# Two attention layers and two expert layers: first queries prepared inside the projection, lower part of the experts' products on GpSimd, chunks written out

## What was changed

In the setup the position table goes to DRAM as 16 rows first, and the 128-fold copy is made from these rows; projection 0 no longer waits for it, and attention 2 waits for both transfers. In the projection GpSimd prepares the first pair's first four tiles of each half (`EARLY` = 8 query tiles are through by then) into `split`, which now lives across both phases. In attention the first `prepare` is gone, the second operands of the first queries are made ahead of `prepare(0, 1)`, and in layer 2 the power of the other eight columns follows the null scores. In the experts the remainder `hid_l` is made by GpSimd, `hidden(0)` of a chunk runs before the last accumulation of the chunk before it, and the loop over pairs of chunks (which turns once) is written out.

```diff
-HEADS_AT, TEMPS_AT, PHASE_AT, QB_AT, LATE_AT = 0, 86 * KB + 512, 96 * KB, 159 * KB, 175 * KB
+HEADS_AT, TEMPS_AT, PHASE_AT, TABLE_AT, QB_AT, LATE_AT = 0, 86 * KB + 512, 96 * KB, 154 * KB, 159 * KB, 175 * KB
...
 # setup_phase, sync
-            sp.dma_start(bias_table[:, :, :], table[:, :].unsqueeze(1).to_broadcast([HEADS, P, POS])).then_inc(keep["table_stored"], 16)
+            sp.dma_start(table_rows[:, :], table[:, :]).then_inc(keep["table_stored"], 16)
+            sp.wait_ge(keep["table_stored"], 16)
+            sp.dma_start(bias_table[:, :, :], table_rows[:, :].unsqueeze(1).to_broadcast([HEADS, P, POS])).then_inc(keep["table_stored"], 16)
...
 # project_phase
-        @block.sync
-        def _(sp):
-            sp.wait_ge(keep["table_stored"], 16)
+        EARLY = 8
+        early_cuts = [(slice(2 * i, 2 * i + 4), slice(2 * at, 2 * at + 4)) for i, at in ((0, 0), (6, 2))]
...
             if cosine:
                 pool.wait_ge(cleared, 4)
+                pool.wait_ge(var_ready, norms + asked - 1)
+                nc.gpsimd.tensor_tensor(krs[:, :], kss[:, :], half[:, 0:TILES], ALU.pow).then_inc(rstd_ready, 1)
+            pool.wait_ge(cleared, 4)
+            link = Chain(pool, keep["pool_did"])
+            qh = q_sb[:, 0, :].rearrange("p (h n d) -> p h n d", h=2, d=DH)
+            split = big["split"]
+            parts = [(qh[:, :, n, :], to) for n, to in early_cuts]
+            if cosine:
+                rq = big["pair_rq"]
                 pool.wait_ge(var_ready, norms + asked)
-                nc.gpsimd.tensor_tensor(krs[:, :], kss[:, :], half[:, 0:TILES], ALU.pow).then_inc(rstd_ready, 1)
+                for n, to in early_cuts:
+                    last = nc.gpsimd.tensor_tensor(rq[:, :, n], big["rq"][:, 0:2, n], half[:, 0:8].rearrange("p (h n) -> p h n", h=2), ALU.pow)
+                last.then_inc(rstd_ready, 1)
+                pool.wait_ge(rstd_ready, norms + asked)
+                pool.wait_ge(q_read, EARLY + 2)
+                for n, to in early_cuts:
+                    last = nc.gpsimd.tensor_tensor(first_q[:, :, to, :], qh[:, :, n, :],
+                                                   rq[:, :, n].unsqueeze(3).to_broadcast([P, 2, 4, DH]), ALU.mult)
+                link.then(last)
+                parts = [(first_q[:, :, :, :], slice(0, QTILES))]
+            pool.wait_ge(q_read, EARLY + 2)
+            for src, to in parts:
+                last = nc.gpsimd.tensor_copy(split[:, :, to, 0:DH], src)
+            link.then(last)
+            for src, to in parts:
+                last = nc.gpsimd.tensor_tensor(split[:, :, to, DH:P], src, split[:, :, to, 0:DH].bitcast(F32), ALU.subtract)
+            link.did(last)
...
 # project_phase, vector: the floor under the query norms in two parts
                 query_norms(k)
+                if cosine and k == EARLY - 1:
+                    floor_norms(EARLY, [n for n, to in early_cuts]).then_inc(var_ready, 1)
...
 # attend_phase, sync
             if cosine:
-                sp.wait_ge(keep["table_stored"], 16)
+                sp.wait_ge(keep["table_stored"], 32)
...
 # attend_phase, gpsimd
-            prepare(0, 0)
+            pool.sem_inc(split_ready, 1)
+            pool.sem_inc(pool_did, steps)
             nulls(0, 0)
-            nulls(0, 1)
+            if cosine:
+                nc.gpsimd.tensor_tensor(rq[:, :, 4:12], big["rq"][:, 0:2, 4:12],
+                                        keep["minus_half"][:, 0:16].rearrange("p (h n) -> p h n", h=2), ALU.pow).then_inc(pool_did, 1)
             cut_bias(0, 0)
-            pool.wait_ge(t_ready, NE + PRE)
-            prepare(0, 1)
             second_operand(3)
             second_operand(0)
+            pool.wait_ge(t_ready, NE + PRE)
+            prepare(0, 1, cosine)
+            nulls(0, 1)
...
 # tail_phase (experts)
-            with eng.Fori(0, NCHUNK // 2 - 1) as pair:
-                c0 = pair * 2
-                for j in range(2):
-                    body(c0 + j, j, False)
-            body(NCHUNK - 2, 0, False)
-            body(NCHUNK - 1, 1, True)
+            for c in range(NCHUNK):
+                body(c, c % 2, c == NCHUNK - 1)
...
 # gpsimd
-            chunks_loop(pool, lambda c, j, last: None if last else split_x(c + 1, 1 - j, last))
...
+            def low_part(c, u):
+                pool.wait_ge(hid_h_ready, c * UNITS + u + 1)
+                hold(pool, keep["held"])
+                nc.gpsimd.tensor_tensor(hid_l[u % 2][:, :], hid[u % 2][:, :], hid_h[u % 2][:, :].bitcast(F32), ALU.subtract).then_inc(hid_l_ready, 1)
+
+            def body(c, j, last):
+                for u in range(UNITS):
+                    low_part(c, u)
+                    if u == TURN + KC + 1 and not last:
+                        split_x(c + 1, 1 - j, last)
+                    if last and ahead_too:
+                        ahead_of_projection(u)
...
 # vector: hidden
-                dve.wait_ge(hid_h_ready, at + 1)
-                nc.vector.tensor_tensor(hid_l[j][:, :], hid[j][:, :], hid_h[j][:, :].bitcast(F32), ALU.subtract).then_inc(hid_l_ready, 1)
...
+            def finish(c, j):
+                add_up(c, j, UNITS - 1)
+                if out is not None:
+                    dve.wait_ge(y_read, c * VALUES + VALUES + 1)
+                    dve.sem_inc(x_ready, 1)
+
             def body(c, j, last):
                 for u in range(UNITS):
                     hidden(c, u)
+                    if u == 0 and c > 0:
+                        finish(c - 1, 1 - j)
                     if u >= NS:
                         add_up(c, j, u - 1)
...
-                add_up(c, j, UNITS - 1)
-                if out is not None:
-                    dve.wait_ge(y_read, c * VALUES + VALUES + 1)
-                    dve.sem_inc(x_ready, 1)
+                if last:
+                    finish(c, j)
```

More of the change, by code:

```diff
@@ L186, in scale_weights, with setup_phase @@
     link.then(nc.vector.tensor_reduce(wkv[:, c, KV:KV + HEADS], heads(prod[:, :]), AX.X, ALU.add))
-def setup_phase(nc, a, keep, bias_table, ahead):
+def setup_phase(nc, a, keep, bias_table, table_rows, ahead):
     with ExitStack() as stack:
@@ L427, in project_phase @@
         kss, krs = core.sb("kss", [P, TILES]), core.sb("krs", [P, TILES])
-        assert core.at <= QB_AT
+        first_q = core.sb("first_q", [P, 2, QTILES, DH]) if cosine else None
+        assert core.at <= TABLE_AT
         qb = big["qb"]
@@ L433, in project_phase @@
         var_ready, rstd_ready = keep["var_ready"], keep["rstd_ready"].sem
-        asked = (known < TILES) + cosine
+        asked = (known < TILES) + 2 * cosine
         norms = keep["rstd_ready"].expect(asked) - asked
@@ L492, in query_norms, with floor_norms @@
                                             ALU.add).then_inc(sq_read, 1)
+            def floor_norms(seen, cuts):
+                dve.wait_ge(sq_read, seen + 2)
+                for n in cuts:
+                    last = nc.vector.tensor_scalar(big["rq"][:, :, n], big["rq"][:, :, n], NORM_EPS2, None, ALU.max)
+                return last
             k_raw = kv[:, :, 0:DH]
@@ L506, in keys_split @@
                 if cosine:
-                    dve.wait_ge(rstd_ready, norms + asked)
+                    dve.wait_ge(rstd_ready, norms + asked - 1)
                     link.then(nc.vector.tensor_tensor(kf[:, :, :], kf[:, :, :], krs[:, :].unsqueeze(2).to_broadcast([P, TILES, DH]), ALU.mult))
@@ L568, in _ @@
             if cosine:
-                dve.wait_ge(sq_read, TILES + 2)
-                link.then(nc.vector.tensor_scalar(big["rq"][:, :, :], big["rq"][:, :, :], NORM_EPS2, None, ALU.max))
+                floor_norms(TILES, (slice(4, 12),))
             dve.wait_ge(link.sem, link.n)
@@ L689, in attend_phase @@
     with ExitStack() as stack:
-        core = Core(nc, stack, f"attend{l}", TEMPS_AT)
-        split = core.sb("split", [P, 2, QTILES, P], F32R)
+        core = Core(nc, stack, f"attend{l}", big["temps_at"])
+        split, rq = big["split"], big["pair_rq"]
         qa = [core.sb(f"qa{j}", [P, TOKENS], F32R) for j in range(2)]
@@ L702, in attend_phase @@
             WIDTHS = (SEQ, 6 * P)
-            qf, rq = core.sb("qf", [P, 2, QTILES, DH]), core.sb("rq", [P, 2, NQ])
+            qf = core.sb("qf", [P, 2, QTILES, DH])
             bias = [keep["square"][:, :].rearrange("p (a k) -> p a k", a=2), core.sb("bias1", [P, 2, WIDTHS[1]])]
@@ L865, in _, with prepare @@
             steps = 3 if cosine else 2
-            def prepare(c, f):
+            def prepare(c, f, powered=False):
                 qh = q_sb[:, bass.ds(c, 1), :].rearrange("p o (h n d) -> p (o h) n d", h=2, d=DH)
@@ L877, in prepare @@
                                                 ALU.pow).then_inc(pool_did, 1)
-                    else:
+                    elif not powered:
                         pool.sem_inc(pool_did, 1)
@@ L1356, in rstds, with ahead_of_projection @@
```

(20 more changed lines are left out.)

## The computation

```
# layers 0 and 2: attention with 16 heads of 64, one shared k and v, causal, one null key
xn = layernorm(x); q = xn @ Wq; k, v = split(xn @ Wkv)
if layer == 0: q = q * 64 ** -0.5;   bias = given array (16, 1024, 1024)
if layer == 2: q = q / |q|; k = k / |k|; scores * 8; bias = small MLP of (i - j)   # one row of 2047 per head
out = softmax(q @ [null_k, k].T + bias) @ [null_v, v]
x = x + layernorm(out @ Wo)

# layers 1 and 3: 8 experts of width 128, top 2, and a shared one of width 256 (two more units)
y = sum over the 2 chosen experts of  weight * ((leaky(x @ gate_e) * (x @ up_e)) @ down_e)
p = (leaky(x @ sh_gate) * (x @ sh_up)) @ sh_down
x = x + y + p
```

## Where the time went without the edit

| what | before |
|---|---|
| time, median of 3 runs | 1868.68 us (1867.57 to 1869.18) |
| the profiled execution: its time, its span | 1874.2 us, 1872.4 us |
| TensorE matmuls busy | 1622.7 us (87%) |
| VectorE busy | 1170.8 us (63%) |
| ScalarE busy | 889.8 us (48%) |
| GpSimd busy | 482.3 us (26%) |
| granted TensorE clock, mean | 0.956 |
| position table: issue, and us to landing | 70.98 us, 95.6 us for 9216 KB |
| load of x, us to landing | 11.8 us for 2048 KB |
| VectorE's remainder of the experts (line 1454), one of 128 x 512 | 0.69 us median, 80 of them; idle before it 63.8 us in all, until ScalarE's upper part |
| GpSimd's remainder of the queries (line 898), one of 128 x 512 | 1.28 us median |
| load of a first bias of layer 0, us to landing | 6.2 us for 1024 KB |
| GpSimd's mask on the bias's diagonals (line 942), its two parts | 1.41 us |
| GpSimd's second operand of four tiles (lines 931, 932) | 0.60 and 0.61 us |
| GpSimd's pow of 128 x 32 (line 875) | 5.43 us |

### Its profile

The page is one execution under the profiler, slowest core; times in us unless marked ns, Lnnn a source line. Parts: engine busy times, 40 slices in busy tenths (PEclk is TensorE's granted clock), DMA queues, the critical chain, the costliest instruction groups (busy, mean ns, idle before and its releaser), DMA issues. The chain is left out here.

```text
span 1872.4 us, 35723 instructions
## 1 busy us (share of the span) xinstructions
PE 1622.7 (87%) x12252; PEld 1325.2 (71%) x12252; DVE 1170.8 (63%) x2734; ACT 889.8 (48%) x1944; POOL 482.3 (26%) x467
## 2 busy tenths in 40 slices
PE   2594999999999998889869679999999999888898
PEld 2342877887778777777755368887888787777776
DVE  5721666666666625777877356666666664557776
ACT  1222666666666622322213356666666664222222
POOL 1302334333333211300002243444434430120000
PEclk9796999999999998999988889999999999989999
DMA  3497233233333320000000101111111112200000
GB/s 92 47 101 130 82 95 94 93 95 91 96 89 97 90 81 28 28 1 1 1 1 1 39 23 37 56 44 52 40 51 45 51 40 60 74 0 12 12 9 15
DMA packets 53164, 98.00 MB, mean 52 GB/s; under 512 B 5826, under 2 KB 32082, under 8 KB 53076
## 3 DMA queue, kind: packets, MB, share of 16 engines
q1 hardware_dynamic: 53076, 96.84, 20.1%
HBM read 85.03 MB, written 11.80 MB: 52 GB/s over the span
## 5 line engine op out<-in xcount | busy, mean ns | idle before, releaser
L1192 DVE CUSTOM_DVE_ANT_0 attend_sim<-attend_s,attend_bias,attend_ns 128x384 f32<-128x384 f32 (+7 forms) x384 | 312.1, 813 | 258.4 <-PE attend_s L1006 181.5
L1129 ACT ACTIVATE attend_sim<-attend_sim,attend_nmax 128x1024 f32<-128x1024 f32 (+7 forms) x512 | 395.3, 774 | 49.6 <-DVE attend_nmax L1192 40.9
L1013 PE MATMUL attend_t<-keep_ident,attend_sim 128*128 128x128 f32 x2304 | 343.5, 276 | 26.1 <-ACT attend_sim L1129 22.6
L1013 PEld LDWEIGHTS attend_t<-keep_ident,attend_sim 128*128 128x128 f32 x2304 | 267.5, 141 | 91.9 <-ACT attend_sim L1129 63.9
L1124 ACT ACTIVATE attend_pt<-attend_t 128x512 f32<-128x512 f32 (+3 forms) x384 | 188.0, 490 | 265.3 <-PE attend_t L1013 263.2
L1006 PE MATMUL attend_s<-layer_ka,attend_qa 128*128 128x512 f32 (+2 forms) x768 | 274.3, 411 | 35.8 <-DVE attend_nmax L1192 22.7
L1047 PE MATMUL attend_o<-attend_pt,layer_v 128*64 128x128 f32 x4608 | 281.3, 276 | 7.9 <-DVE attend_pt L1170 6.2
L1047 PEld LDWEIGHTS attend_o<-attend_pt,layer_v 128*64 128x64 f32 x4608 | 251.4, 137 | 30.7 <-issue 30.7
L1006 PE MATMUL attend_s<-layer_kb,layer_qb 128*128 128x512 f32 (+2 forms) x768 | 227.2, 350 | 0.0
L1170 DVE COPY attend_pt<-attend_t 128x512 f32<-128x512 f32 (+3 forms) x384 | 211.6, 551 | 4.3 <-PE attend_t L1013 3.1
L1006 PEld LDWEIGHTS attend_s<-layer_ka,attend_qa 128*128 128x128 f32 x768 | 126.1, 191 | 79.2 <-DVE attend_nmax L1192 42.3
(11 more groups left out here) (223 smaller groups left out, 2528.8 us busy)
## 6 DMA issues: line engine op xcount, KB each, us to landing
attend_rows<-scratch SPq DMA_DIRECT2D x32, 512.0 KB
bias_table<-early_table SPq DMA_DIRECT2D x1, 9216.0 KB, 95.6
attend_bias<-in_fside_16xSxS SPq DMA_DIRECT2D x8, 1024.0 KB, 6.2
keep_square<-bias_table SPq DMA_DIRECT2D x8, 1024.0 KB, 5.0
attend_bias<-in_fside_16xSxS SPq DMA_DIRECT2D x8, 896.0 KB, 5.2
attend_bias<-in_fside_16xSxS SPq DMA_DIRECT2D x8, 768.0 KB, 6.1
attend_bias<-bias_table SPq DMA_DIRECT2D x8, 768.0 KB, 4.3
attend_bias<-in_fside_16xSxS SPq DMA_DIRECT2D x8, 640.0 KB, 4.4
```

The source lines that it names most:

```text
L1013: last = nc.tensor.transpose(t_ps[slot_of(g)][:, u * P:(u + 1) * P], sim[m % RING][:, (first + u) * P:(first + u + 1) * P], ident[:, :])
L1129: nc.scalar.activation(sim[m % RING][:, 0:width], sim[m % RING][:, 0:width], ACT.Exp, bias=nmax[:, t:t + 1], scale=-1.0, accum_out=rsum[:, ...
L1192: nc.vector.tensor_tensor_reduce(sim[m % RING][:, 0:width], s_ps[short][:, 0:width], tile, -1.0, ns0[:, t:t + 1], ALU.add, ALU.min, nmax[: ...
```

## A guess before measuring

TensorE standing still at each attention layer's start and VectorE pacing the experts were taken as the bounds; 17 (layer 0) + 15 (layer 2) + 43 (experts) = 75 us less gave 1794 us, range 1778 to 1813.

## Timing with the edit

Faster: a run takes 3.6% less time than it did.

The changed kernel takes 1801.24 us (median of 4 runs, 1797.98 to 1803.15) against 1868.93 us in the same comparison; the ratio is 0.9637, with a 95% interval of 0.962 to 0.9654. That is 67.7 us less. The two profiled executions differ by more, 72.2 us of span (1872.4 against 1800.2): the one of before lies 5 us above its median.

What follows compares the result with a forecast made beforehand.

Steps and rivals of the forecast that it cites:

- VectorE loses 0.69 us of subtraction and the 0.7 us wait ahead of it.: Experts, each unit: VectorE, which sets the pace, sheds 0.69 us of work and 0.7 us of waiting.
- 5.5 us for each of six chunks, and 10 for the two last ones: Experts: six chunks save 5.5 us each, 33, and the two last ones 10, most of it in layer 1.
- the 46 forecast: Experts: a chunk of ten units, 42 us on TensorE, takes about 46 with turns and logits, against 52.4.
- The boundary gap: Experts, between chunks: the 2.3 us gap goes, as the next chunk's first unit precedes the last accumulation.
- GpSimd's time in a steady unit: Experts: GpSimd's subtraction, 1.28 us, fits into the 4.2 us a unit costs TensorE.
- First score near 162, so 17 us less: Start of attention 0: without the table wait and with early preparation, first score near 162 instead of 179.1 us.
- The condition for it, the table's copy off the queue in time: Layer 0: the table's copy from DRAM, estimated at 55 us, must leave the queue by 153 us, ahead of bias loads.
- 15 us less: Start of attention 2: first score near 1071 us instead of 1086.5, saving 15 us.
- The power on half the columns: Start of attention 2: this power, an estimated 2.7 us, stays ahead of the first score.
- The way to a slower kernel: Experts: GpSimd's subtraction takes 5 us, costing 24 more; with layer 0's gain lost, near 1878 us; slower 0.02.
- The loop: Experts: dropping the loop is worth nothing, as it turns once.

## Afterwards

### Why the prediction came out as it did

The forecast was 1794 us (1778 to 1813), 75 us less; measured were 1801.24 us, 67.7 us less, and 72.2 between the profiled executions. The direction and the places were right. One term, the start of attention 0, was too large, and the reason behind the largest, the experts, was only half right.

**The main cause: VectorE's order in the experts, 36.8 of the 67.7 us.** Before, VectorE stood still 0.70 us or more in every unit for ScalarE's upper part, with the weighted sum waiting behind it, and at every chunk boundary the next chunk's first product waited behind the last sum. The timeline of the kernel before, from the second chunk of layer 3 into the third:

```profile
1763.68 0.69 DVE L1452 TENSOR_TENSOR moe_hid<-moe_up,moe_leaky 128x512 f32<-128x512 f32 x1
...
1765.07 0.69 DVE L1454 TENSOR_TENSOR moe_hid_l<-moe_hid,moe_hid_h 128x512 fp32r<-128x512 f32 x1 [0.70 <-ACT moe_hid_h L1576]
...
1765.68 1.65 DVE L1467 SCALAR_TENSOR_TENSOR moe_acc<-moe_yp,moe_pick,moe_acc 128x256 f32<-128x256 f32 x4
...
1767.48 0.36 PE L1667 MATMUL moe_yp<-moe_wh_down,moe_hid_h 128*128 128x256 f32 x1 [1.04 <-DVE moe_acc L1467]
...
1769.24 1.66 DVE L1467 SCALAR_TENSOR_TENSOR keep_x<-moe_yp,moe_pick,moe_acc 128x256 f32<-128x256 f32 x4 [1.07 <-PE moe_yp L1667]
...
1771.22 0.69 DVE L1448 TENSOR_TENSOR moe_leaky<-moe_gate,moe_low 128x512 f32<-128x512 f32 x1 [0.32 <-DVE keep_x L1467]
...
1774.18 0.39 PE L1667 MATMUL moe_yp<-moe_wh_down,moe_hid_h 128*128 128x256 f32 x1 [2.29 <-DVE moe_hid_l L1454]
```

TensorE idles 1.04 us for the delayed sum and 2.29 us for the chain behind the last one. With both taken away a middle chunk runs at 44.5 us instead of 52.4, TensorE without a gap, and the experts at 391.5 instead of 434.2. With both put back the kernel took 1838.02 us instead of 1801.24, with the subtraction alone back behind the product on VectorE 1830.45, with the last sum alone back at the chunk's end 1828.25. The two overlap: either stall alone holds TensorE up, so undoing one gives back most of what undoing both does. The rest of the gain lies at the starts of attention: with the first queries' preparation and the order there put back the kernel takes 19.4 us more, with the table copied and waited for as before 9.9 more. Together with the 36.8 of the experts that is 66.1 of the 67.7 us.

**"VectorE loses 0.69 us of subtraction and the 0.7 us wait ahead of it."** This step was half right: it counted work and wait as one, and took GpSimd for what helps. With the subtraction left on VectorE, only moved behind the weighted sum, the kernel took 1802.97 us, the same within the runs. In the total, then, it is the wait that counts. In a middle chunk of layer 3, 49.4 us with the subtraction behind the product become 46.1 once its wait is gone, and 44.5 once the work is gone as well; with the subtraction still on VectorE, the chain that ended last runs through VectorE in units with routing and at the chunk boundary. What the work's move gains in a chunk, 1.6 us, GpSimd gives back in the layer's first chunk, which takes 57.4 us against 52.9 with the subtraction behind the sum.

**"5.5 us for each of six chunks, and 10 for the two last ones": 43, measured 42.7.** For the two last chunks that was right: they gained 8.5 and 1.3 us. For the six others the sum held by luck, as two errors cancelled: the four middle chunks gained 7.4 to 7.9 us each (44.5 instead of the 46 forecast), but the first chunk of each layer only 1.1. The boundary gap, forecast at 2.3 us, was 1.9 to 2.3 us of idle TensorE at the six boundaries, and none is left; it was worth more than its length, as the granted clock behind four of them was 0.79. The 42.7 us compare two single executions, too: with both moves undone the experts took 429.3 us and not the 434.2 of the kernel before, and the clock behind the boundaries makes most of that difference.

In the first chunk GpSimd's first subtraction waits in its own queue behind the layer norm of the attention output, and TensorE behind it; the timeline of the changed kernel, experts 3:

```profile
1610.31 0.61 ACT L1629 ACTIVATE moe_hid_h<-moe_hid 128x512 fp32r<-128x512 f32 x1
1610.48 4.64 POOL L1406 TENSOR_TENSOR moe_y<-moe_y,keep_g_out 128x1024 f32<-128x1024 f32 x2 [4.55 <-ACT moe_y L1656]
...
1615.20 4.49 POOL L1409 TENSOR_TENSOR keep_x<-keep_x,moe_y 128x2048 f32<-128x2048 f32 x1
1619.65 2.50 POOL L1413 TENSOR_TENSOR moe_hid_l<-moe_hid,moe_hid_h 128x512 fp32r<-128x512 f32 x2
...
1620.97 0.58 PE L1720 MATMUL moe_yp<-moe_wh_down,moe_hid_h 128*128 128x256 f32 x1 [14.47 <-POOL moe_hid_l L1413]
```

The upper part is ready at 1610.9 us, the remainder follows at 1620.9, and TensorE has idled 14.47 us, where it idled 6.92 in the kernel before. The forecast looked at GpSimd's time in a steady unit (1.28 us, and it is 1.29) and not at what its queue holds when the first unit arrives.

**"First score near 162, so 17 us less" in layer 0: the term of the sum that was mis-sized.** The stretch from the projection's end to the first score shrank by 17.4 us, from 26.6 to 9.2, as forecast, but the first score came at 166.1, 13.0 us earlier. The store of the 16 rows ahead of the copy was left out, and the setup ends with it: projection 0 starts 2.3 us later, and lasts 2.1 us longer. With the table copied from SBUF again, and waited for, the kernel took 1811.11 us, and projection 0 started at 72.9 and lasted 79.9 us, as before. The longer projection shows a granted clock of 0.69 in its first 22.3 us, where the kernel before had 0.83 in 20.2. Of the five other kernels with the table in rows, two show 0.69 and a projection of 81.8 and 82.0 us, three 0.76 and 80.6. In all six TensorE idles 5.8 us between its last matmul of the setup and its first of the projection, in the two kernels without the rows 3.9. The longer idling and the lower clock go together in these traces, but why the clock rises later was not tried.

**The condition for it, the table's copy off the queue in time.** It was estimated at 55 us and took 34.5; as it ends long before attention 0 either way, this moved nothing.

**"15 us less" in layer 2:** 16.2. With the preparation put back into attention, and the old order there, the kernel took 1820.68 us and the stretch from the projection's end to the first score 21.7 us, against 22.0 before and 5.8 in the changed kernel. The power on half the columns, estimated at 2.7 us, took 2.90.

**The way to a slower kernel.** The forecast named one: GpSimd's subtraction taking 5 us beside VectorE's work instead of 1.28. The 80 of them took 103.3 us, 1.29 each. They cost VectorE's large instructions nothing either: a sum of 128 x 256 takes 0.48 us in both kernels.

**The loop** was taken as worth nothing. That is argued and not shown, as no run put the loop alone back. With both moves in the experts undone and the chunks written out, the first chunk of each layer lasts as long as inside the loop; the second is 1.6 us shorter in layer 1 and 0.2 in layer 3, and the 1.6 go with a granted clock of 1.00 instead of 0.79. The other changes, undone in three parts, account for 66.1 of the 67.7 us, which leaves little for the loop.

### What to carry to other kernels

Before moving work to another engine because one is late, look at what stands ahead of it in the queue: an instruction that waits for a third engine holds back everything behind it, and a later place in the same queue can be worth as much as another engine. When work does move, check what the new engine's queue holds at the first use, not only what it has time for in the steady state. And when two stalls are removed together, undo each alone: here they cost 29 and 27 us, but 37 together.

### What the runs showed of the hardware

The copy of 9216 KB took 95.6 us (94.8 in the run that put it back) from a source on 16 partitions of SBUF, and 34.5 us from 16 rows in DRAM (32.9 to 34.3 in the five other runs with the rows): 99 and 274 GB/s (9216 x 1024 bytes over the time). The Trainium skill (SBUF — State Buffer, "Door 1: The DMA port swizzle") gives 104 GB/s at 1 MiB for partitions 0 to 15, because few ports serve them; the first figure agrees.

VectorE's small comparison of the routing, 128 x 32 with both operands in SBUF, takes 0.18 to 0.19 us at the median in both kernels, and 0.19 at most in the kernel before. In the changed one six of the 16 take 0.59 to 0.70: in six of the eight chunks the first of the two comparisons starts while a subtraction of GpSimd runs. In VectorE's timeline of the changed kernel, and in GpSimd's:

```profile
1706.71 0.70 DVE L1482 TENSOR_TENSOR moe_pick<-keep_iota,moe_top_f 128x32 f32<-128x32 f32 x2
```

```profile
1705.97 1.29 POOL L1413 TENSOR_TENSOR moe_hid_l<-moe_hid,moe_hid_h 128x512 fp32r<-128x512 f32 x1 [2.94 <-ACT moe_hid_h L1629]
```

The row of VectorE holds the pair. Its first comparison starts while GpSimd's subtraction runs (1705.97 to 1707.26), takes 0.60 us and ends 0.05 us after that subtraction, as it does in all six chunks; the second takes 0.18. The Trainium skill (SBUF — State Buffer, "Who interferes with whom") says that a VectorE instruction with two SBUF inputs contends with a GpSimd instruction that reads SBUF, and one with at most one such input, outside the two-port modes, does not; the trace agrees, as the large sums, with one operand in PSUM, stay at 0.48 us. It costs nothing here: from 1667.54 to 1712.02 the chain that ended last runs through TensorE alone.

The granted clock behind a chunk boundary at which TensorE had idled differs between boundaries of one execution. Over the 8 us or so behind it, it was 0.79, a mix of its two levels (1.2 and 2.4 GHz), at four of the six boundaries of the kernel before (TensorE had idled 1.9 to 2.3 us), at three of six with the last sum back at the chunk's end (2.6 to 2.8 us) and at one of six with both moves undone (1.9 to 2.1 us); behind the others it was 1.00, the upper level. The same work took 8.3 us at 0.79 and 6.8 at 1.00. What decides between the two stays open. In the changed kernel, where TensorE does not idle there, a middle chunk shows 1.00 throughout.
